# The first self attention's two heads in the two halves of TensorE's rows, with three of four split products and a new order inside a unit

## The chip, the cores and the metric

The kernel runs on one core of a Trainium2 chip. The metric is the device time of one execution in microseconds, from the first to the last instruction of the program with what the launch adds; lower is better. Times of single operations come from one execution recorded by the hardware profiler. TensorE is called PE in rows, with PEld for its weight loads; VectorE is DVE, ScalarE ACT, GpSimd POOL, and SyncE, which here only issues transfers, SP (SPq in a timeline).

## The reference

The program is a decoder of two layers on 4 sequences of 512 positions of width 512: self attention, cross attention on a context, and a mixture of experts, each added to its input, twice. What the change touches is the first self attention, here with the projections left out:

```python
# B=4 sequences, 32 query heads, 8 key heads (4 queries share one), 512 positions, head width 16
qg = q.reshape(b, N_KV, N_GROUPS, s, HEAD_DIM)
scores = jnp.einsum('bkgqd,bkld->bkgql', qg, k) * SCALE
attn = jax.nn.softmax(scores, axis=-1)
out = jnp.einsum('bkgql,bkld->bkgqd', attn, v)
```

## The kernel before

**Phases.** The program runs in phases that are separated by a barrier of all engines: projections (qkv0), the first self attention (attn0), output projection (proj0), cross attention, the first experts, and the same for the second layer. Profile names leave the number of a phase and of a buffer out, so attn in a row is either self attention; the times tell them apart.

**Split products.** An f32 value is held as a high part with few mantissa bits, which TensorE's fast one-pass format keeps exactly, and a low part, the rest. The projections store q and k as `qT_hi`, `qT_lo`, `kT_hi`, `kT_lo` in memory. A score is the sum of hi x hi, hi x lo, lo x hi and lo x lo. The parts are stacked along the contraction, so one matmul sums them: rows 0 to 63 of `q_st` and `k_st` hold 4 x 16 rows, 64 to 95 are zeros, rows 96 and 97 hold in `q_st` the negated maximum, high and low part, and in `k_st` ones.

**A unit** is one key head of one sequence with its four query heads; there are 32. Pass 1 (`pass_1`, L626) makes scores with queries on partitions, 16 matmuls of 96 rows and 512 keys, one for each head and block of 128 queries, into a ring of three banks `s1_ps`; VectorE takes each one's negated maximum (L735). The 128 x 16 maxima are transposed on TensorE (L635), split by VectorE in two short operations (L725, L727), and SyncE copies both parts into rows 96 and 97 of `q_st` (L523). Pass 2 (`pass_2`, L647) makes the scores again with keys on partitions, 16 matmuls of 98 rows, so that the maximum is already subtracted; ScalarE takes the exponential of two matmuls' output at a time (L602) into `probs`. The weighted sum (`weighted_sum`, L665), f32 with 32 columns for each head, is four bursts of four matmuls (eight records), one for each block of keys, into `o_ps`; ScalarE copies it out (L582) and SyncE stores outputs and sums of weights (L547).

**Order.** Each engine has its own program, and they meet by semaphores alone. `pipeline` writes a software pipeline: step s loads unit s (stage 0), runs pass 1 of unit s-1 (stage 1), the transpose of unit s-2 (stage 2), pass 2 and weighted sum of unit s-3 (stage 3) and the copy and store of unit s-4 (stage 4). Four buffers of `q_st`, `k_st` and `v` exist; a loop does four steps in one turn. TensorE's step writes pass-2 and pass-1 matmuls alternately, a burst after every second group and the last at the end of the step. The SyncE program of a step is the maximum rows, then nine loads, then eight stores:

```python
if st.live(2):
    sp.wait_ge(max_ready, t + 1)
    for row, src in ((96, max_hi), (97, max_lo)):   # L523
...
if st.live(0):
    if st.reused(0):
        sp.wait_ge(pv_done, NB * (t - NS) + NB)     # last burst of the unit four back
    ...                                             # L537, L538: q and k, four times; L539: v
if st.live(4):
    sp.wait_ge(o_copied, COPIES * (t + 1))
    ...                                             # L547: 4 outputs, 4 sums
```

Pass 1 waits for its loads, and pass 2 begins with a wait for the maximum rows (`max_in`). GpSimd meanwhile splits the context for a later phase (`context_split`). At the start of the phase ScalarE fills zero rows and rows of ones in all four buffers, ten operations each (L565 to L571), and TensorE's first matmul waits for that.

## Time and profile before

| | us |
|---|---|
| time before, median of 3 runs | 3111.0 (3110.38 to 3117.73) |
| span of the profiled execution | 3119.6 (no time of its own beside it) |
| full units of the first self attention | 192 to 647 |

The spans and starts of rows are microseconds from the first instruction of the profiled execution. A busy matmul can overlap its neighbour: how often one starts tells more than how long it lasts. "Idle before" is time in which the engine stood before the row's first instruction, with what released it.

### The profile page before, as it was taken

To read this page: it belongs to the slowest core of one execution; us is meant where nothing else is said; L and a number is where in the kernel's file an instruction comes from. 1 tells how busy PE (TensorE), PEld (TensorE's weight loads), DVE (VectorE), ACT (ScalarE), POOL (GpSimd) and SP (SyncE) were. 2 spreads that over 40 slices of the span, in tenths; PEclk is the share of its full clock that TensorE was granted. 3 is DMA by queue.
4 is the path that set the end of the run, shared out by engine and by line. 5 is a ranking of instruction groups with operands and counts; after the bars stand their busy time and mean duration, and the time that the engine had idled before them with its cause. 6 is when DMAs were issued, how large, how long until landed. Compare 5 with 4: busy or idle time off the path is not lost. (4 is left out here: it accounts for less than half of the span.)

```text
span 3119.6 us, 44408 instructions
## 1 busy us (share of the span) xinstructions
PE 2360.3 (76%) x12912; PEld 1731.4 (56%) x12912; DVE 1925.7 (62%) x3088; ACT 1236.1 (40%) x1768; POOL 883.2 (28%) x562
## 2 busy tenths in 40 slices
PE   5679989967688832399989956599963942599899
PEld 4534434435455511388879945466653731488798
DVE  5457767727588875688843347567724663477644
ACT  2245555542322211487841113233431210588621
POOL 1240000002000044299951102000015233588721
PEclk9879999989799955699999978699986965799999
DMA  3383333327344442444323223423245140466443
GB/s 121 112 194 74 56 54 54 59 59 250 113 125 128 114 176 29 128 152 134 122 95 104 96 92 93 107 70 86 62 142 179 64 156 14 137 217 196 144 141 105
DMA packets 275164, 355.14 MB, mean 114 GB/s; under 512 B 86825, under 2 KB 157769, under 8 KB 271209
## 3 DMA queue, kind: packets, MB, share of 16 engines
q1 hardware_dynamic: 212840, 272.66, 30.0%
q0 software_dynamic: 19200, 60.08, 5.9%
q10 hardware_dynamic: 43008, 20.98, 2.3%
q8 instruction: 59, 0.97, 0.1%
q14 instruction: 57, 0.46, 0.0%
HBM read 362.40 MB, written 108.15 MB: 151 GB/s over the span
## 5 line engine op out<-in xcount | busy, mean ns | idle before, releaser
L735 DVE TENSOR_REDUCE attn_neg_max<-attn_s_ps 128x1 f32<-128x512 f32 (+3 forms) x768 | 441.4, 615 | 187.6 <-PE attn_s_ps L626 103.1
L602 ACT ACTIVATE attn_probs<-attn_st_ps 128x1024 f32<-128x1024 f32 (+3 forms) x384 | 338.8, 916 | 368.2 <-PE attn_st_ps L647 194.1
L626 PE MATMUL attn_s_ps<-attn_k_st,attn_q_st 96*128 96x512 f32 (+3 forms) x768 | 306.9, 434 | 74.4 <-issue 23.2
L647 PE MATMUL attn_st_ps<-attn_q_st,attn_k_st 98*128 98x512 f32 (+3 forms) x768 | 300.4, 426 | 7.0 <-ACT attn_probs L602 6.7
L647 PEld LDWEIGHTS attn_st_ps<-attn_q_st,attn_k_st 98*128 98x128 f32 x768 | 146.6, 192 | 189.3 <-issue 139.9
L626 PEld LDWEIGHTS attn_s_ps<-attn_k_st,attn_q_st 96*128 96x128 f32 x768 | 152.0, 201 | 147.0 <-issue 73.4
L2041 DVE TENSOR_TENSOR ffn0experts_up_lo<-ffn0experts_up_raw,ffn0experts_up_hi 128x1408 fp32r<-128x1408 f32 x80 | 189.8, 2372 | 40.8 <-ACT ffn0experts_up_hi L1937 40.8
L979 POOL MEMSET proj_ones<- 128x2 f32 x2 | 0.2, 96 | 745.5 <-POOLq L111 745.5
L665 PE MATMUL attn_o_ps<-attn_probs,attn_v 128*32 128x512 f32 (+3 forms) x1536 | 185.2, 554 | 31.2 <-ACT attn_probs L602 29.4
L2041 DVE TENSOR_TENSOR ffn1experts_up_lo<-ffn1experts_up_raw,ffn1experts_up_hi 128x1024 fp32r<-128x1024 f32 x96 | 141.8, 1478 | 85.9 <-ACT ffn1experts_up_hi L1937 85.9
L1930 POOL TENSOR_TENSOR ffn0experts_dn_lo<-ffn0experts_dn_raw,ffn0experts_dn_hi 128x1536 fp32r<-128x1536 f32 x40 | 186.8, 4670 | 18.4 <-ACT ffn0experts_dn_hi L1970 16.5
L1930 POOL TENSOR_TENSOR ffn1experts_dn_lo<-ffn1experts_dn_raw,ffn1experts_dn_hi 128x1024 fp32r<-128x1024 f32 x48 | 136.5, 2843 | 38.5 <-ACT ffn1experts_dn_hi L1970 38.5
L626 PE MATMUL cross_s_ps<-cross_k_st,cross_q_st 128*128 128x512 f32 (+1 forms) x256 | 93.0, 453 | 71.3 <-DMA cross_v<-in_ctx_slices 40.5
L1937 ACT ACTIVATE ffn1experts_up_hi<-ffn1experts_up_raw 128x1024 fp32r<-128x1024 f32 x96 | 101.4, 1058 | 83.7 <-DMA ffn1experts_up_raw<-in_w_up 83.7
L392 POOL TENSOR_TENSOR qkv_q_cos<-qkv_qkv,qkv_cos 128x640 f32<-128x640 f32 x32 | 51.7, 1616 | 283.0 <-ACT qkv_qkv L339 283.0
L735 DVE TENSOR_REDUCE cross_neg_max<-cross_s_ps 128x1 f32<-128x512 f32 x128 | 84.6, 661 | 65.3 <-PE cross_s_ps L626 65.2
L602 ACT ACTIVATE cross_probs<-cross_st_ps 128x1024 f32<-128x1024 f32 x64 | 65.4, 1024 | 130.4 <-PE cross_st_ps L647 130.4
L1937 ACT ACTIVATE ffn0experts_up_hi<-ffn0experts_up_raw 128x1408 fp32r<-128x1408 f32 x80 | 110.2, 1378 | 16.0 <-DMA ffn0experts_up_raw<-in_w_up 16.0
L704 DVE RECIPROCAL cross_inv<-cross_o_sb 64x128 f32<-64x128 f32 x128 | 115.4, 925 | 1.1
L665 PE MATMUL cross_o_ps<-cross_probs,cross_v 128*128 128x512 f32 x256 | 115.3, 593 | 0.4 <-ACT cross_probs L602 0.4
L626 PEld LDWEIGHTS cross_s_ps<-cross_k_st,cross_q_st 128*128 128x128 f32 (+1 forms) x256 | 53.1, 218 | 94.3 <-DMA cross_v<-in_ctx_slices 49.0
L647 PE MATMUL cross_st_ps<-cross_q_st,cross_k_st 128*128 128x512 f32 (+1 forms) x256 | 99.4, 476 | 0.0
(497 smaller groups left out, 6551.6 us busy)
## 6 DMA issues: line engine op xcount, KB each, us to landing
ffn0experts_up_raw<-in_w_up SPq DMA_DIRECT2D x40, 1408.0 KB
ffn1experts_up_raw<-in_w_up SPq DMA_DIRECT2D x48, 1024.0 KB
ffn0experts_dn_raw<-in_w_down SPq DMA_DIRECT2D x40, 768.0 KB
ffn1experts_dn_raw<-in_w_down SPq DMA_DIRECT2D x48, 512.0 KB
ffn_y<-ffn1experts_y SPq DMA_DIRECT2D x48, 256.0 KB
ffn_y<-ffn0experts_y SPq DMA_DIRECT2D x40, 256.0 KB
qT_hi<-qkv_qT_hi ACTq DMA_DIRECT2D x32, 256.0 KB
qT_lo<-qkv_qT_lo ACTq DMA_DIRECT2D x32, 256.0 KB
```

Source lines behind the costliest of these rows:

```text
L392: pool.tensor_tensor(q_cos[q][:, :].rearrange("p (g f) -> p g f", f=half), qkv[q][:, 0:NQK].rearrange("p (g f) -> p g f", f=half), cos[:, ...
L602: act.activation(probs[buf][:, :, q0:S], st_ps[g % 2][:, :, q0:S], ACT.Exp, scale=a.scale).then_inc(exp_ready, 1)
L626: mm = pe.matmul(out[:, 0:keys], q_st[n][p][0:rows, h, qt * P:(qt + 1) * P], k_st[n][p][0:rows, 0:keys], start=n == 0, stop=n == last and ...
L647: mm = pe.matmul(out[:, q0:S], k_st[n][p][0:rows, kc * P:(kc + 1) * P], q_st[n][p][0:rows, h, q0:S], start=n == 0, stop=n == last and not ...
L665: mm = pe.matmul(out[MV * h:MV * h + MV, q0:S], lhsT, src[:, q0:S], start=kc == 0, stop=kc == KC - 1)
L704: dve.reciprocal(inv[:, cols], sum_sb[p][:, cols] if banked else o_sb[p][VW:2 * VW, cols]).then_inc(fin_step, 1)
L735: dve.tensor_reduce(neg_max[p % 2][:, col:col + 1], s1_ps[g % RING][:, 0:keys], AX.X, ALU.max, negate=True).then_inc(s1_read, 1)
L979: pool.memset(ones[:, :], 1.0).then_inc(ones_set, 1)
L1930: pool.tensor_tensor(dn_lo[p][:, :, :], dn_raw[p][:, :, :], dn_hi[p][:, :, :].bitcast(F32), ALU.subtract).then_inc(dn_lo_ready, 1)
L1937: act.activation(hi[:, chunks, :], raw[:, chunks, :], ACT.Copy).then_inc(up_hi_ready, 1)
L2041: dve.tensor_tensor(lo[:, chunks, :], raw[:, chunks, :], hi[:, chunks, :].bitcast(F32), ALU.subtract).then_inc(up_lo_ready, 1)
```

## The change

The first self attention gets a phase function of its own, `paired_attention_phase`; the second self attention and the cross attention keep `attention_phase`. The lo x lo product is left out, so a score's contraction is 48 rows (pass 1) and 50 with the two maximum rows (pass 2). Partitions 0 to 49 hold one head and 64 to 113 a second: r in the code is this half. A pass-2 group is the two halves' matmuls into the two banks of one `st_ps`, and a pass-1 pair is two matmuls into two banks of the ring. High and low parts of q and k are now slices of one tensor, and one load writes 32 rows that hold q's high part twice, row by row. `q_st` has two heads (hp) along its free axis. The transposed maxima go to `o_ps`, not to a bank of the ring; `probs` has eight buffers. ScalarE fills only the ones beside v, and SyncE copies the rows of ones. A step's weighted sum is three bursts at groups 4, 5 and 7 and the last one at group 1 of the next step; the transpose stands at group 3. In a SyncE step the loads now come first, then the stores, and the maximum rows (four transfers) last.

```diff
+def paired_attention_phase(nc, name, qT, kT, v_dram, attnT, sums, ident_dram, side_job=None):
...
+    HD, KVH, KC, NS, RING = 16, 8, S // P, 4, 3
+    units, scale = B * KVH, HD ** -0.5
+    ROWS, TOP = 3 * HD, 3 * HD + 2
+    NP = 2 * KC
+    G1 = 2 * NP
+    BANK = [g % RING for g in range(G1 - 1)] + [1]
+    NB = KC
...
+    def reads_before(g):
+        if g == G1 - 1:
+            return g - 1
+        if g >= RING:
+            return g - RING + 1
+        return (-3, 0, -1)[g]
...
+            sp.dma_start(ident[:, :], ident_dram).then_inc(consts_in, 16)
+            sp.wait_ge(ones_set, 1)
+            for p in range(NS):
+                for r in range(2):
+                    sp.dma_start(k_st[p][64 * r + ROWS:64 * r + TOP, :].bitcast(F32), ones[0:2, :]).then_inc(ones_in, 16)
+            def step(st):
+                if st.live(0):
+                    t, p = st.item(0), st.slot(0)
+                    if st.reused(0):
+                        sp.wait_ge(st_ready, NP * (t - NS) + NP)
+                        sp.wait_ge(pv_done, NB * (t - NS) + NB - 1)
+                    batch, kv = bass.ds(t // KVH, 1), t % KVH
+                    keys = kT[:, batch, bass.ds(kv * HD, HD), :].rearrange("n b d t -> d n (b t)")
+                    for r in range(2):
+                        def queries(part):
+                            heads = qT[part:part + 1, batch, bass.ds(kv * 4 * HD, 4 * HD), :].rearrange("o b (h a d) t -> d (o b a) h t", a=2, d=HD)
+                            return heads[:, r:r + 1, :, :].rearrange("d o h t -> d (o h) t")
+                        for hp in range(2):
+                            sp.dma_start(q_st[p][64 * r:64 * r + 2 * HD, hp, :].bitcast(F32),
+                                         queries(0)[:, hp:hp + 1, :].to_broadcast([HD, 2, S])).then_inc(loaded[p], 16)
+                        sp.dma_start(q_st[p][64 * r + 2 * HD:64 * r + ROWS, :, :].bitcast(F32), queries(1)).then_inc(loaded[p], 16)
+                        sp.dma_start(k_st[p][64 * r:64 * r + 2 * HD, :].bitcast(F32), keys).then_inc(loaded[p], 16)
+                        sp.dma_start(k_st[p][64 * r + 2 * HD:64 * r + ROWS, :].bitcast(F32), keys[:, 0, :]).then_inc(loaded[p], 16)
+                    if st.reused(0):
+                        sp.wait_ge(pv_done, NB * (t - NS) + NB)
+                    sp.dma_start(v[p][:, :, 0:HD], v_dram[bass.ds(t // KVH * S, S), bass.ds(kv * HD, HD)].rearrange("(c p) d -> p c d", p=P)).then_inc(loaded[p], 16)
+                if st.live(4):
+                    t, p = st.item(4), st.slot(4)
+                    sp.wait_ge(o_copied, t + 1)
+                    for h in range(4):
+                        sp.dma_start(rows_of(t, attnT, h * HD, HD), o_sb[p][32 * h:32 * h + HD, :]).then_inc(stored[p], 16)
+                        total = sums[bass.ds(t // KVH, 1), bass.ds(t % KVH * 4 + h, 1), :].rearrange("b r t -> (b r) t")
+                        sp.dma_start(total, o_sb[p][32 * h + HD:32 * h + HD + 1, :]).then_inc(stored[p], 16)
+                if st.live(2):
+                    t, p = st.item(2), st.slot(2)
+                    sp.wait_ge(max_ready, t + 1)
+                    for r in range(2):
+                        for n, src in enumerate((max_hi, max_lo)):
+                            row = 64 * r + ROWS + n
+                            sp.dma_start(q_st[p][row:row + 1, :, :].bitcast(F32).rearrange("o h (c t) -> o (h c) t", t=P),
+                                         src[p][NP * r:NP * r + NP, :].bitcast(F32)).then_inc(max_in[p], 16)
...
+            act.wait_ge(ones_set, 1)
+            for p in range(NS):
+                act.activation(v[p][:, :, HD:2 * HD], ones[:, 0:KC * HD].rearrange("p (c d) -> p c d", d=HD), ACT.Copy).then_inc(filled, 1)
...
+            def pass_2(st, g):
+                t, p = st.item(3), st.slot(3)
+                if g == 0:
+                    pe.wait_ge(max_in[p], 64 * st.uses(3))
+                if st.reused(3) or NP * t + g >= 2:
+                    pe.wait_ge(exp_ready, NP * t + g - 1)
+                kc, hp = divmod(g, 2)
+                for r in range(2):
+                    half = slice(64 * r, 64 * r + TOP)
+                    mm = pe.matmul(st_ps[g % 2][:, r, :], k_st[p][half, kc * P:(kc + 1) * P], q_st[p][half, hp, :], start=True, stop=True)
+                mm.then_inc(st_ready, 1)
+            def pass_1(st, pair):
+                t, p = st.item(1), st.slot(1)
+                if pair == 0:
+                    pe.wait_ge(loaded[p], 16 * N_LOADS * st.uses(1))
+                hp, qt = divmod(pair, KC)
+                for r in range(2):
+                    g = 2 * pair + r
+                    half = slice(64 * r, 64 * r + ROWS)
+                    before = reads_before(g)
+                    if before > 0 or not st.first(1):
+                        pe.wait_ge(s1_read, G1 * t + before)
+                    pe.matmul(s1_ps[BANK[g]][:, :], q_st[p][half, hp, qt * P:(qt + 1) * P], k_st[p][half, :],
+                              start=True, stop=True).then_inc(s1_ready, 1)
+            def transpose_max(st):
+                t, p = st.item(2), st.slot(2)
+                pe.wait_ge(s1_read, G1 * (t + 1))
+                if st.live(4):
+                    pe.wait_ge(o_copied, st.item(4) + 1)
+                pe.transpose(o_ps[0:G1, 0:P], neg_max[p % 2][:, :], ident[:, :]).then_inc(max_ps_ready, 1)
+            def weighted_sum(st, stage, kc):
+                t, p = st.item(stage), st.slot(stage)
+                pe.wait_ge(exp_ready, NP * t + 2 * kc + 2)
+                if kc == 0:
+                    if not st.first(stage):
+                        pe.wait_ge(o_copied, t)
+                    if st.live(2):
+                        pe.wait_ge(max_ready, st.item(2) + 1)
+                for h in range(4):
+                    mm = pe.matmul(o_ps[32 * h:32 * h + 32, :], v[p][:, kc, :], probs[2 * kc + h // 2][:, h % 2, :],
+                                   start=kc == 0, stop=kc == KC - 1)
+                mm.then_inc(pv_done, 1)
+            def step(st):
+                for g in range(NP):
+                    if st.live(3):
+                        pass_2(st, g)
+                    if st.live(1):
+                        pass_1(st, g)
+                    if g == 1 and st.live(4):
+                        weighted_sum(st, 4, KC - 1)
+                    if g == T_AT and st.live(2):
+                        transpose_max(st)
+                    if g in PV_AT and st.live(3):
+                        weighted_sum(st, 3, PV_AT.index(g))
+            pipeline(pe, units, 4, step, NS)
...
-    qT = [scratch(f"qT_{part}", [B, D, S]) for part in ("hi", "lo")]
-    kT = [scratch(f"kT_{part}", [B, KV, S]) for part in ("hi", "lo")]
+    qT_both, kT_both = scratch("qT", [2, B, D, S]), scratch("kT", [2, B, KV, S])
+    qT, kT = [qT_both[n] for n in range(2)], [kT_both[n] for n in range(2)]
...
-    attention_phase(nc, "attn0", self_attention(*qT, *kT, v, 16, False), ident, None, head_rows(attnT, 16, sums),
-                    side_job=context_split(ctx_rows, *ctx_split))
+    paired_attention_phase(nc, "attn0", qT_both, kT_both, v, attnT, sums, ident, side_job=context_split(ctx_rows, *ctx_split))
```

The order of SyncE's instructions in the first step of the loop, before: maximum rows, then loads (an ISA row computes an address in registers).

```order
L523 DMA attn_q_st_2<-attn_max_hi 1x16x128
L523 DMA attn_q_st_2<-attn_max_lo 1x16x128
L532 ISA
L537 ISA x2
L537 DMA attn_q_st_0<-qT_hi 16x4x512
L538 ISA
L538 DMA attn_k_st_0<-kT_hi 16x512
L537 DMA attn_q_st_0<-qT_hi 16x4x512
L538 DMA attn_k_st_0<-kT_lo 16x512
L537 DMA attn_q_st_0<-qT_lo 16x4x512
L538 DMA attn_k_st_0<-kT_hi 16x512
L537 DMA attn_q_st_0<-qT_lo 16x4x512
```

The same place in the changed program. The step starts with the loads, of another shape (32x1x512 writes 32 rows).

```order
L822 ISA
L830 ISA x2
L830 DMA attn_q_st<-qT 32x1x512
L830 ISA
L830 DMA attn_q_st<-qT 32x1x512
L832 ISA
L832 DMA attn_q_st<-qT 16x2x512
L833 ISA
L833 DMA attn_k_st<-kT 32x1x512
L834 DMA attn_k_st<-kT 16x512
L830 ISA
L830 DMA attn_q_st<-qT 32x1x512
```

Of the q and k loads ten stand where eight stood, and six of the nine after the first have an address computation ahead of them where one of seven had. At the end of the changed step, after the last store, SyncE has these rows.

```order
L844 DMA sums<-attn_o_sb 1x512
L847 REGISTER_ALU
L851 DMA attn_q_st<-attn_max_hi 1x8x128
L851 DMA attn_q_st<-attn_max_lo 1x8x128
L851 DMA attn_q_st<-attn_max_hi 1x8x128
L851 DMA attn_q_st<-attn_max_lo 1x8x128
```

Four maximum rows stand at the end of the step where two stood at its start. On TensorE, one step of before, from its first pass-2 matmul (L647) with transpose (L635), pass 1 (L626) and bursts (L665):

```order
L647 MATMUL attn_st_ps<-attn_q_st_1,attn_k_st_1 128x512
L635 MATMUL attn_s_ps<-attn_ident,attn_neg_max 16x128
L647 MATMUL attn_st_ps<-attn_q_st_1,attn_k_st_1 128x512
L626 MATMUL attn_s_ps<-attn_k_st_3,attn_q_st_3 128x512 x2
L647 MATMUL attn_st_ps<-attn_q_st_1,attn_k_st_1 128x512
L626 MATMUL attn_s_ps<-attn_k_st_3,attn_q_st_3 128x512
L647 MATMUL attn_st_ps<-attn_q_st_1,attn_k_st_1 128x512
L626 MATMUL attn_s_ps<-attn_k_st_3,attn_q_st_3 128x512
L647 MATMUL attn_st_ps<-attn_q_st_1,attn_k_st_1 128x512 x2
L626 MATMUL attn_s_ps<-attn_k_st_3,attn_q_st_3 128x512 x2
L647 MATMUL attn_st_ps<-attn_q_st_1,attn_k_st_1 128x512
```

and one step of the changed program from its start (L903 is pass 2, L917 pass 1, L936 a burst, L925 the transpose; x2 are the two halves):

```order
L903 MATMUL attn_st_ps<-attn_q_st,attn_k_st 128x512 x2
L917 MATMUL attn_s_ps<-attn_k_st,attn_q_st 128x512 x2
L903 MATMUL attn_st_ps<-attn_q_st,attn_k_st 128x512 x2
L917 MATMUL attn_s_ps<-attn_k_st,attn_q_st 128x512 x2
L936 MATMUL attn_o_ps<-attn_probs,attn_v 32x512 x4
L903 MATMUL attn_st_ps<-attn_q_st,attn_k_st 128x512 x2
L917 MATMUL attn_s_ps<-attn_k_st,attn_q_st 128x512 x2
L903 MATMUL attn_st_ps<-attn_q_st,attn_k_st 128x512 x2
L917 MATMUL attn_s_ps<-attn_k_st,attn_q_st 128x512 x2
L925 MATMUL attn_o_ps<-attn_ident,attn_neg_max 16x128
L903 MATMUL attn_st_ps<-attn_q_st,attn_k_st 128x512 x2
```

Two pass-2 and two pass-1 matmuls alternate now; the burst of the unit before is behind the second group, and the transpose has moved from behind the first pass-2 matmul to behind the fourth group.

## Rows read from the trace of the kernel before

**Rows 1.** Busy time of the engines in stretches: PE, PEld, DVE, ACT, POOL, clock, DMA, GB/s

```profile
168.40:190.00 21.60, 19.83 (x34) 9.43 (x34) 19.36 (x34) 1.07 (x1) 10.19 (x8) 0.50 0.71 207
192.00:647.00 455.00, 409.35 (x1943) 184.91 (x1946) 320.17 (x538) 252.76 (x269) 16.66 (x9) 0.99 0.36 70
648.00:673.00 25.00, 18.51 (x93) 6.57 (x97) 0.56 (x2) 16.73 (x18) 0.00 (x0) 1.00 0.05 12
```

**Rows 2.** Timeline of the phase's start and end: start, duration, engine, line

```profile
151.87 0.34 SPq L512 DMA_DIRECT2D attn_ident<-in_ident  x1
...
168.43 9.51 PE L626 MATMUL attn_s_ps<-attn_k_st,attn_q_st 96*128 96x512 f32 x16 [22.79 <-ACT attn_v L571]
...
191.68 1.19 PE L626 MATMUL attn_s_ps<-attn_k_st,attn_q_st 96*128 96x512 f32 x2 [0.30 <-issue]
...
647.90 0.50 PE L647 MATMUL attn_st_ps<-attn_q_st,attn_k_st 98*128 98x512 f32 x1
...
660.88 1.20 PE L647 MATMUL attn_st_ps<-attn_q_st,attn_k_st 98*128 98x512 f32 x4
```

**Rows 3.** Timeline of TensorE inside one full unit

```profile
411.97 0.50 PE L626 MATMUL attn_s_ps<-attn_k_st,attn_q_st 96*128 96x512 f32 x1
412.40 1.07 PE L665 MATMUL attn_o_ps<-attn_probs,attn_v 128*32 128x512 f32 x8
...
413.73 0.40 PE L626 MATMUL attn_s_ps<-attn_k_st,attn_q_st 96*128 96x512 f32 x1
413.98 0.64 PE L647 MATMUL attn_st_ps<-attn_q_st,attn_k_st 98*128 98x512 f32 x2
...
421.56 1.07 PE L665 MATMUL attn_o_ps<-attn_probs,attn_v 128*32 128x512 f32 x8 [0.88 <-ACT attn_probs L602]
```

**Rows 4.** Timeline of VectorE in the same unit

```profile
409.43 4.27 DVE L735 TENSOR_REDUCE attn_neg_max<-attn_s_ps 128x1 f32<-128x512 f32 x7 [0.61 <-PE attn_s_ps L626]
```

**Rows 5.** Groups by line, 250 to 650 us: busy, mean ns, idle before

```profile
L735 DVE TENSOR_REDUCE attn_neg_max<-attn_s_ps 128x1 f32<-128x512 f32 x424 | 268.2, 684 | 65.8 <-PE attn_s_ps L626 65.2
L602 ACT ACTIVATE attn_probs<-attn_st_ps 128x1024 f32<-128x1024 f32 x214 | 210.3, 1022 | 142.3 <-PE attn_st_ps L647 141.0
...
L725 DVE CAST attn_max_hi<-attn_s_ps 16x128 fp32r<-16x128 f32 x27 | 7.5, 279 | 49.6 <-PE attn_s_ps L635 49.6
```

**Rows 6.** Timeline of SyncE's issuing in one full unit

```profile
408.84 0.53 SPq L523 DMA_DIRECT2D attn_q_st<-attn_max_hi  x1
409.43 0.58 SPq L523 DMA_DIRECT2D attn_q_st<-attn_max_lo  x1
410.55 0.36 SPq L537 DMA_DIRECT2D attn_q_st<-qT_hi  x1
411.18 0.34 SPq L538 DMA_DIRECT2D attn_k_st<-kT_hi  x1
411.62 0.37 SPq L537 DMA_DIRECT2D attn_q_st<-qT_hi  x1
...
414.56 0.39 SPq L539 DMA_DIRECT2D attn_v<-v  x1
415.43 2.07 SPq L547 DMA_DIRECT2D attnT<-attn_o_sb  x4
417.75 1.70 SPq L547 DMA_DIRECT2D sums<-attn_o_sb  x4
```

**Rows 7.** SyncE's waits, 250 to 650 us: total, times, longest

```profile
SPq L523 <- DVE attn_max_lo L727: 121.6, 27, 10.6
```

**Rows 8.** Timeline of TensorE in the first projection, 256-column matmuls

```profile
41.92 0.28 PE L378 MATMUL qkv_kv_ps<-qkv_w_lo,qkv_xT_hi 128*128 128x256 f32 x1
42.04 0.28 PE L378 MATMUL qkv_kv_ps<-qkv_w_hi,qkv_xT_lo 128*128 128x256 f32 x1
```

**Rows 9.** Issues by line, 150 to 700 us: KB each, us to landing

```profile
attn_k_st<-kT_hi SPq DMA_DIRECT2D x64, 32.0 KB, 3.5
...
inverses<-proj_inv_sb SPq DMA_DIRECT2D x1, 256.0 KB, 2.0
```

97 lines of the change are left out of this document (added).

## The prediction

> **What bounds it now.** I began with the busy shares by stretch [rows 1]. The first self attention's full units run from 192 to 647 us with TensorE busy 409 of 455 us (90%), VectorE 70%, ScalarE 56%, clock 0.99. Thirty units lie between the first pass-1 matmul of the third one, at 191.7, and the first matmul after the last, at 647.9 [rows 2]: 15.2 us each. Nothing outside this phase is edited; the question is what its unit becomes.
>
> TensorE's order of time inside a unit [rows 3] shows a matmul of either pass every 0.25 us (413.73, 413.98) and a burst of eight weighted-sum records that moves its neighbours apart by 1.76 us (411.97 to 413.73), so a burst costs 1.76 - 2 x 0.24 = 1.28. Thirty-two matmuls and four bursts are 7.7 + 5.1 = 12.8 us; the rest is the transposed maximum and waits such as the 0.88 us for the last exponential. TensorE is the bound, its waits included.
>
> Next I asked how far down the others let it go. VectorE's reductions follow each other every 0.61 us (seven in 4.27) [rows 4], and the two short operations on the maxima take 0.28 each with a gap [rows 5]: 16 x 0.61 + 2 x 0.3 = 10.4 us. ScalarE is busy 16.73 us for the two units of the drain [rows 1], 8.4 each; its exponentials are 210.3 us for 214, 0.98 each [rows 5]. The queue that an engine table does not show is SyncE's [rows 6]: from the first maximum row at 408.84 to the end of the stores at 419.45 it issues for 10.6 us without a break, then waits for the next maxima, 121.6 us in 27 waits, 4.5 each [rows 7]. It is two thirds full.
>
> **The change, TensorE.** Half of the score rows go (48 and 50 in place of 96 and 98), and two heads lie at partitions 0 and 64. If the halves run side by side, a pair takes one matmul's time. Bounds: 0.24 (one matmul) and 0.48 (two) [rows 3]. The weight loads do not prevent 0.24: in the projection a load and a 256-column matmul go by every 0.12 us [rows 8], so two loads fit. I take 0.24, because the burst shows four 32-column tiles at work together: eight records of some 0.6 us each in 1.07 us [rows 3]. That is a split by columns; no row shows one by rows. Sixteen pairs are 3.8 us, four bursts 5.1, with the transpose and its neighbours 0.4: 9.3 us.
>
> The Trainium skill ("TensorEngine Tiling (Array Packing)", Key Properties) says that changing the tiling mode drains the engine, which speaks against mixing 64-row pairs with 32-column bursts. Here the trace has that drain already in the 1.28 us of a burst, and the count of bursts stays four; by the rule the sum is unchanged.
>
> **The change, SyncE.** Everything that a unit issues, from the pitches of [rows 6]. A load whose address is computed first starts 0.63 after the one ahead (410.55 to 411.18), one without 0.45. The order list shows ten q and k loads, six of the nine gaps with such a computation: 6 x 0.63 + 3 x 0.46 = 5.2. Then the v load 0.62 + 0.07 for one more register operation; v to the first store 0.87; eight stores to their end 4.0; register operation and gap 0.1; four maximum rows in place of two, 4 x 0.59 = 2.35; to the next first load 0.54 + 0.1. Sum S = 13.9 us against 10.6. This is over every engine's need, so the queue becomes the bound. The unseen price is that of the loads which write 32 rows from 16: it lies between 0.33 us (k, 0.34) and 0.58 us (a maximum row). I take the 0.37 of the q loads, the same tensor pair and row length.
>
> **The ring through it.** In the new order SyncE's loads come first and wait for the third weighted sum of the unit four back, the last thing TensorE does in its step; the maximum rows are issued last, and TensorE's next step begins with a wait for them. Queued behind SyncE's wait are v, stores and maxima; behind TensorE's wait are both passes, hence all of VectorE. One SyncE turn (S), a landing (A) and one TensorE step (D) then span two units: T = max(S, (S + A + D) / 2). A: a store-like transfer lands 2.0 us after issue, a load 3.5 [rows 9]; with nothing heavy ahead of the small rows I take 2.0, or 1.4 after its issue ends. D: 0.8 to the first reduction (a pass-2 pair's 0.24, then a matmul's 0.40 and the hand-over); 14 reductions and the maxima must pass before the last pass-1 matmul, 14 x 0.61 + 0.6 = 9.1; VectorE now stands 65.2 us in 27 units for pass 1, 2.4 per unit or 0.6 per burst [rows 5], three of them 1.5 to 1.8; last pair and burst 1.5. D = 13.0. T = max(13.9, (13.9 + 1.4 + 13.0) / 2 = 14.15); I take 14.1. ScalarE and VectorE need 8.4 and 10.4 and are covered; freed of this ring a step would be some 12.9.
>
> **Sum.** Full units: 30 x (15.2 - 14.1) = 33 us gained. Start: TensorE first waited 22.79 us, released by ScalarE's fills, until 168.43 [rows 2]. They shrink from forty operations to four. In their place SyncE, whose first issue stands at 151.87, waits 0.7 for the ones, issues eight rows of them (8 x 0.46 = 3.7) and eleven loads (5.8), to 162.1, and the last lands 3.5 later [rows 9], at 165.6: 3 us earlier. Two VectorE-paced steps of 16 x 0.6 follow without the old turn between them and end near 185.5 where the third began at 191.7: 6 us in all. Drain: the last two units without pass 1 took 13.0 each (647.90 to 660.88 [rows 2]) for 8.4 of ScalarE work. Each exponential pair waits there for four pass-2 matmuls and a burst, 4 x 0.24 + 1.28; with pairs at 0.24 that wait halves, and I take 9.5 each, between 8.4 and 13.0: 7 us. Together 33 + 6 + 7 = 46 us. The profiled execution spans 3119.6 us, 8.6 over the median of the runs; both fall alike. 3111 - 46 = **3065 us**. Byte traffic is no term: a unit's loads shrink from 672 to 608 KB, and the DMA engines are 0.36 busy [rows 1].
>
> **Rivals.**
> 1. *The halves run one after another* (17%). For it: no row shows rows split, and these are 4-byte operands. A pair costs 0.48, D grows by eight pass-2 pairs, 1.9 us, to 14.9; T = (13.9 + 1.4 + 14.9) / 2 = 15.1, start 6 and drain 2: about 3100. TensorE's own list, 12.8 and waits, agrees.
> 2. *SyncE does not pace it* (13%): the extra loads or maximum rows issue faster than costed. Then D alone, T = 12.9: 30 x 2.3 + 13 = 82, 3030 us. Against it: the 0.53 and 0.58 of the present maximum rows. The Trainium skill ("DMA: Bandwidth & Descriptors", Issuing engines are not separate DMA queues) calls the time to initiate a transfer usually small relative to the transfer, which would give this result; the trace has 10.6 us of issuing in a unit of 15.2.
> 3. *Dearer issue* (11%). If the four 32-row loads cost 0.58, S = 14.7 and the time is 3083. If all ten did, S = 16.0: 30 x 0.8 - 13 = 11 us slower, 3122. It turns the sign once S passes 15.6.
> 4. *Slower by the clock* (6%). TensorE would be busy 9.3 of 14.1 us, with a pause at each step's start. At 0.5 clock its pairs and bursts double, D is about 17.5, T = 16.4: 3111 + 36 - 13 = 3134. It decides the sign if over six tenths of the stage runs so ((15.6 - 14.1) / (16.4 - 14.1)). Against it: the drain now is busy 18.5 of 25 us, 74%, and was granted 1.00. For it: the start, with one matmul per 0.6 us, was granted 0.50 [rows 1, 2].
>
> **How the numbers follow.** The forecast has 50% (3050 to 3080), rivals 17, 13, 11 and 6%, and 3% for none of them. The range reaches to rival 2 below and to rival 1 and the milder half of 3 above: 3025 to 3105. 0.3% is 9 us, about what a measurement here tells from no change. Faster: 50 + 13, most of rival 1 (13) and half of 3 (4): 80%. Same 9%, slower 11%.
>
> **What would show it.** In the profile after: SyncE's wait for maxima gone from 4.5 us to near none, its loads starting as its maximum rows end; TensorE idle 1 us or more at each step's first pass-2 pair, released by a DMA; pairs of one pass starting together and the next pair 0.24 us later; a unit of 14.1 us; VectorE idle 3 to 4 us per unit; clock at 1.00. Wrong if pairs stand 0.48 apart, if SyncE still waits over 1 us for maxima, if a 32-row load takes over 0.5 us, or if the stage shows stretches at 0.5 clock.

## The result and the profile after

The changed kernel takes 3170.4 us (median of 4 runs, 3164.3 to 3171.6) against 3112.6 of the kernel before on the same chip (four runs, one more than the 3111.0 at the start rests on): 1.6% slower, ratio 1.0162 [1.0141, 1.0184]. The forecast was 3065 (3025 to 3105), with 11% on slower. The direction was wrong.

Three stretches of the phase, cut at the same places as [rows 2]: from TensorE's first matmul to the third unit, the thirty full units, and the drain. The columns are those of [rows 1]: PE, PEld, DVE, ACT, POOL, clock, DMA, GB/s.

```profile
168.50:202.60 34.10, 19.50 (x37) 8.80 (x39) 19.96 (x34) 0.00 (x0) 9.94 (x7) 0.50 0.76 228
202.60:694.90 492.30, 399.17 (x1934) 146.84 (x1930) 313.99 (x539) 249.84 (x269) 16.63 (x9) 0.79 0.21 56
694.90:722.90 28.00, 18.90 (x114) 4.88 (x114) 1.72 (x4) 17.15 (x20) 0.07 (x1) 0.92 0.07 16
```

The full units take 492.3 us, 16.4 each, against 15.1 measured in the same way before; TensorE's clock is 0.79 in them and was 0.99. TensorE is busy for 399 us, hardly less than the 409 of [rows 1], with half the score rows: what the halves saved came back as matmuls at half clock, and for 93 us of the stretch TensorE is idle.

TensorE's timeline holds both sides of the story (start, duration, engine, line; in brackets the idle time before a row and what ended it):

```profile
415.36 0.50 PE L903 MATMUL attn_st_ps<-attn_q_st,attn_k_st 50*128 50x512 f32 x2
415.70 0.39 PE L917 MATMUL attn_s_ps<-attn_k_st,attn_q_st 48*128 48x512 f32 x2
415.93 0.39 PE L903 MATMUL attn_st_ps<-attn_q_st,attn_k_st 50*128 50x512 f32 x2
416.17 0.39 PE L917 MATMUL attn_s_ps<-attn_k_st,attn_q_st 48*128 48x512 f32 x1
416.88 0.50 PE L917 MATMUL attn_s_ps<-attn_k_st,attn_q_st 48*128 48x512 f32 x1 [0.32 <-DVE attn_neg_max L973]
417.30 1.06 PE L936 MATMUL attn_o_ps<-attn_probs,attn_v 128*32 128x512 f32 x8
...
427.39 1.06 PE L936 MATMUL attn_o_ps<-attn_probs,attn_v 128*32 128x512 f32 x8
432.38 0.79 PE L903 MATMUL attn_st_ps<-attn_q_st,attn_k_st 50*128 50x512 f32 x2 [3.92 <-DMA attn_q_st<-attn_max_lo]
...
435.10 1.93 PE L936 MATMUL attn_o_ps<-attn_probs,attn_v 128*32 128x512 f32 x8
```

Two matmuls of a pair (x2) lie within 0.39 us and the next pair starts 0.23 to 0.24 later (415.70, 415.93, 416.17): the halves run side by side. The step that begins at 415.36 does its last work with the burst at 427.39, whose end is 13.1 us after its start. Then TensorE stands until the maximum rows land, and starts again with pairs of 0.79 and a burst of 1.93 us, which took 1.06 at full clock.

SyncE's timeline of the same step answers to [rows 6]:

```profile
415.92 1.47 SPq L830 DMA_DIRECT2D attn_q_st<-qT  x2
417.69 0.34 SPq L832 DMA_DIRECT2D attn_q_st<-qT  x1
418.31 0.58 SPq L833 DMA_DIRECT2D attn_k_st<-kT  x1
419.00 0.53 SPq L834 DMA_DIRECT2D attn_k_st<-kT  x1
419.71 1.32 SPq L830 DMA_DIRECT2D attn_q_st<-qT  x2
...
423.26 0.40 SPq L837 DMA_DIRECT2D attn_v<-v  x1
424.14 0.37 SPq L842 DMA_DIRECT2D attnT<-attn_o_sb  x1
...
427.95 0.23 SPq L844 DMA_DIRECT2D sums<-attn_o_sb  x1
428.29 0.76 SPq L851 DMA_DIRECT2D attn_q_st<-attn_max_hi  x1
429.11 0.66 SPq L851 DMA_DIRECT2D attn_q_st<-attn_max_lo  x1
429.82 0.63 SPq L851 DMA_DIRECT2D attn_q_st<-attn_max_hi  x1
430.50 0.63 SPq L851 DMA_DIRECT2D attn_q_st<-attn_max_lo  x1
431.74 1.47 SPq L830 DMA_DIRECT2D attn_q_st<-qT  x2
```

From first load to first load are 15.8 us without a break, where the prediction had 13.9. The waits of 300 to 640 us, which hold 20.4 units (326 of VectorE's reductions, 16 a unit; total, times, longest):

```profile
DVE attn_neg_max L973 <- PE attn_s_ps L917: 130.6, 82, 5.4
...
PE attn_st_ps L903 <- DMA attn_q_st<-attn_max_lo: 25.4, 12, 3.9
...
SPq L830 <- PE attn_o_ps L936: 17.6, 10, 2.6
```

SyncE stands 17.6 / 20.4 = 0.9 us per unit and issues in the other 15.8 (a unit is 16.7 in this stretch, 16.4 over all thirty); VectorE, which stood 2.4 us per unit [rows 5], stands 6.4.

**The phase's accounts**, from its first SyncE issue, in both profiled executions: the third unit begins at 39.8 before and 48.2 after (+8.4); thirty units, up to the last pass-1 matmul, take 454.0 and 492.3 (+38.3); the drain, from there to the next phase's first load, 33.8 and 28.0 (-5.8). That is +40.9 of the 49.0 us between the spans; 2.5 more lie ahead of the phase and 5.6 behind it, in code that is the same. The medians are 57.8 apart, since the profiled execution of before was 8.6 above its median. These last 17 us are no effect of a step that I can name: 17 runs of the kernel before on one chip spread from 3106 to 3130.

### The profile page after: what moved, and what is told of

Read it like the earlier page. It is cut to its first block and busy times, and to the rows that moved or that the text cites. A ratio compares the mean times of both kernels' runs of the same rounds, so it can differ in the third digit from the quotient of the medians.

```text
span 3168.6 us, 44716 instructions
## 1 busy us (share of the span) xinstructions
PE 2349.0 (74%) x12912; PEld 1692.1 (53%) x12912; DVE 1920.9 (61%) x3088; ACT 1218.1 (38%) x1732; POOL 880.1 (28%) x561
## 5 line engine op out<-in xcount | busy, mean ns | idle before, releaser
L973 DVE TENSOR_REDUCE attn_neg_max<-attn_s_ps 128x1 f32<-128x512 f32 x512 | 322.3, 682 | 210.2 <-PE attn_s_ps L917 209.8
L885 ACT ACTIVATE attn_probs<-attn_st_ps 128x1024 f32<-128x1024 f32 x256 | 254.8, 1024 | 293.0 <-PE attn_st_ps L903 292.2
L917 PE MATMUL attn_s_ps<-attn_k_st,attn_q_st 48*128 48x512 f32 x512 | 185.5, 519 | 64.4 <-DVE attn_neg_max L973 37.8
L936 PE MATMUL attn_o_ps<-attn_probs,attn_v 128*32 128x512 f32 x1024 | 174.6, 760 | 17.4 <-DVE attn_max_lo L963 15.5
L903 PE MATMUL attn_st_ps<-attn_q_st,attn_k_st 50*128 50x512 f32 x512 | 145.5, 563 | 44.4 <-DMA attn_q_st<-attn_max_lo 43.0
L735 DVE TENSOR_REDUCE attn_neg_max<-attn_s_ps 128x1 f32<-128x128 f32 (+3 forms) x256 | 118.2, 480 | 83.8 <-PE attn_s_ps L629 81.2
L903 PEld LDWEIGHTS attn_st_ps<-attn_q_st,attn_k_st 50*128 50x128 f32 x512 | 59.8, 229 | 199.8 <-issue 134.7
L917 PEld LDWEIGHTS attn_s_ps<-attn_k_st,attn_q_st 48*128 48x128 f32 x512 | 89.4, 240 | 127.1 <-DVE attn_neg_max L973 92.6
L602 ACT ACTIVATE attn_probs<-attn_st_ps 128x1024 f32<-128x1024 f32 (+3 forms) x128 | 87.2, 705 | 172.0 <-PE attn_st_ps L650 171.2
L626 PE MATMUL cross_s_ps<-cross_k_st,cross_q_st 128*128 128x512 f32 (+1 forms) x256 | 91.3, 446 | 73.0 <-DMA cross_v<-in_ctx_slices 41.2
L626 PE MATMUL attn_s_ps<-attn_k_st,attn_q_st 96*128 96x128 f32 (+3 forms) x256 | 99.3, 410 | 30.9 <-DMA attn_v<-v 14.1
L665 PE MATMUL cross_o_ps<-cross_probs,cross_v 128*128 128x512 f32 x256 | 115.4, 593 | 0.4 <-ACT cross_probs L602 0.4
```

The lines of the kernel that those rows point to most:

```text
L626: mm = pe.matmul(out[:, 0:keys], q_st[n][p][0:rows, h, qt * P:(qt + 1) * P], k_st[n][p][0:rows, 0:keys], start=n == 0, stop=n == last and ...
L665: mm = pe.matmul(out[MV * h:MV * h + MV, q0:S], lhsT, src[:, q0:S], start=kc == 0, stop=kc == KC - 1)
L735: dve.tensor_reduce(neg_max[p % 2][:, col:col + 1], s1_ps[g % RING][:, 0:keys], AX.X, ALU.max, negate=True).then_inc(s1_read, 1)
L885: act.activation(probs[g][:, :, :], st_ps[g % 2][:, :, :], ACT.Exp, scale=scale).then_inc(exp_ready, 1)
L903: mm = pe.matmul(st_ps[g % 2][:, r, :], k_st[p][half, kc * P:(kc + 1) * P], q_st[p][half, hp, :], start=True, stop=True)
L917: pe.matmul(s1_ps[BANK[g]][:, :], q_st[p][half, hp, qt * P:(qt + 1) * P], k_st[p][half, :], start=True, stop=True).then_inc(s1_ready, 1)
```

## Experiments

Their times stand in one table. Unit, third unit and drain are taken from each trace as in the accounts above; the clock is that of 250 to 600 us. Each ratio is to the kernel before on the same chip: its median there was 3125.7 for 1 to 4, 3120.9 for 5 to 8 and 3124.1 for 9 to 11, so between these groups compare ratios, not times.

| kernel | us | ratio [95%] | third unit | unit | drain | clock |
|---|---|---|---|---|---|---|
| before | 3112.6 | 1 | 39.8 | 15.1 | 33.8 | 1.00 |
| after | 3170.4 | 1.0162 [1.0141, 1.0184] | 48.2 | 16.4 | 28.0 | 0.79 |
| 1 stores on GpSimd | 3111.7 | 0.9945 [0.9922, 0.9968] | 49.0 | 14.2 | 32.3 | 0.91 |
| 2 filler matmuls | 3214.5 | 1.0281 [1.0253, 1.0309] | 47.2 | 17.8 | 28.8 | 0.83 |
| 3 loads of 16 rows | 3156.4 | 1.0104 [1.0078, 1.0129] | 49.7 | 15.6 | 28.1 | 0.83 |
| 4 before, 12 stores more | 3168.1 | 1.0144 [1.0115, 1.0174] | 39.8 | 16.4 | 38.2 | 0.95 |
| 5 = 1 and 3 | 3105.1 | 0.9935 [0.9918, 0.9953] | 50.8 | 13.9 | 32.2 | 0.92 |
| 6 = 5, pass 2 twice | 3108.0 | 0.9945 [0.9926, 0.9965] | 49.6 | 14.3 | 32.7 | 0.98 |
| 7 maxima before stores | 3137.0 | 1.0046 [1.0028, 1.0064] | 47.3 | 15.5 | 28.1 | 0.81 |
| 8 = 5, ones later | 3091.2 | 0.9897 [0.9878, 0.9916] | 33.5 | 14.3 | 32.3 | 0.90 |
| 9 ones later alone | 3157.4 | 1.0126 [1.0099, 1.0152] | 35.5 | 16.7 | 27.4 | 0.77 |
| 10 = 3, 7 and 9 | 3102.9 | 0.9940 [0.9924, 0.9955] | 33.9 | 14.5 | 26.5 | 0.89 |
| 11 = 8, maxima first | 3273.8 | 1.0490 [1.0466, 1.0514] | 47.2 | 19.7 | 32.3 | 0.68 |

**1. The eight stores leave SyncE.**

```diff
 SyncE, stage 4:
-    for h in range(4):
-        sp.dma_start(rows_of(...), o_sb...)
-        sp.dma_start(total, o_sb...)
 GpSimd, after the side job:
+    for h in range(4):
+        pool.dma_start(rows_of(...), o_sb...)
+        pool.dma_start(total, o_sb...)
```

> The changed kernel with the eight stores of a unit issued by GpSimd instead of SyncE. Queue theory (SyncE's turn of 15.8 us paces the unit of 16.6 us, and the long wait for the maximum rows lowers the clock as a consequence): the turn falls by 4.4 to 11.4 us, the ring (11.4 + 1.3 + 13) / 2 = 12.9, so a unit of about 13 us, the clock at 1.00 in the stage, the wait for the maximum rows near nothing, and 3170 - 30 x 3.6 = about 3060 us. Clock theory (48-row pairs in themselves are too little work and drop the clock to 0.5 whatever the queue does): the unit stays at or above 16 us, the half-clock share stays near 40%, time 3155 to 3175.

Measured 3111.7. TensorE hardly waits for a maximum row any more (once from 250 to 600 us, 0.5 us); SyncE waits for TensorE, as its waits from 300 to 600 us show:

```profile
SPq L830 <- PE attn_o_ps L939: 48.8, 22, 2.6
SPq L822 <- PE attn_st_ps L906: 13.4, 11, 1.8
```

With the same work on TensorE, VectorE and ScalarE, the 57.8 us over the kernel before have become 14.0 below it, 72 us. With the stores out of SyncE's queue the loss is gone: the queue was its cause. The time is still 52 us above the 3060 that the queue theory gave. The clock is 0.91 and not 1.00, so the unit is 14.2 and not 13, and the third unit still begins at 49.0. The units are 13.0 or 13.1 us long where the clock is full and 14.5 to 15.7 where part of them runs at half.

**2. Filler against the clock.** Twelve matmuls whose output nobody reads stand ahead of TensorE's wait for the maximum rows (and behind its wait for the bank that they write).

```diff
+    for n in range(12):
+        pe.matmul(st_ps[0][:, 0, :], k_st[p][0:ROWS, 0:P], k_st[p][0:ROWS, :], ...)
     pe.wait_ge(max_in[p], 64 * st.uses(3))
```

> The changed kernel with 12 matmuls of 48 rows that nobody reads ahead of TensorE's wait for the maximum rows, in each step from the fourth on. Queue theory: they lie in the idle 3 to 4 us, keep the clock at 1.00 and leave the unit at SyncE's own turn of 15.8 us in place of 16.6: 3170 - 25 = about 3145. If the clock alone made the loss, the unit would fall to 13 to 14 us and the time to 3080 to 3100. If TensorE's work mattered, the 2.9 us would be added: above 3200.

Measured 3214.5, which is the third expectation's "above 3200", and the clock rose only from 0.79 to 0.83. The filler lies in the ring itself (a step of TensorE has to end before SyncE's loads go on), so it lengthens what it was to cover. As a test of the clock it says nothing clean; 6 is the better one.

**3. Loads of 16 rows.** Twelve in place of ten, each part of q and k where it is needed; none writes 32 rows (casts and semaphores are left out here).

```diff
+    for n, (qn, kn) in enumerate(((0, 0), (0, 1), (1, 0))):
+        rows = slice(64 * r + n * HD, 64 * r + n * HD + HD)
+        sp.dma_start(q_st[p][rows, :, :], queries(qn))
+        sp.dma_start(k_st[p][rows, :], keys[:, kn, :])
```

> The changed kernel with twelve loads of 16 rows each (q high twice, q low, k high twice, k low, for each half) in place of six of 32 rows and four of 16. Theory that the price hangs on the 32-row shape (0.57 to 0.66 us against 0.37 before): the loads take 12 x 0.46 = 5.5 in place of 7.1 us, the turn 14.2, the unit about 14.9, time about 3120. Theory that every load of this program is dear (0.53 or more whatever its shape): twelve take 7.3 us, the unit stays at 16.6 or grows, time 3170 to 3185.

Measured 3156.4, unit 15.6, where the theory of the 32-row shape gave about 3120 and 14.9. SyncE's timeline:

```profile
416.39 0.36 SPq L831 DMA_DIRECT2D attn_q_st<-qT  x1
417.03 0.33 SPq L832 DMA_DIRECT2D attn_k_st<-kT  x1
417.46 0.37 SPq L831 DMA_DIRECT2D attn_q_st<-qT  x1
418.01 0.32 SPq L832 DMA_DIRECT2D attn_k_st<-kT  x1
...
421.82 0.37 SPq L832 DMA_DIRECT2D attn_k_st<-kT  x1
422.51 0.40 SPq L835 DMA_DIRECT2D attn_v<-v  x1
```

Twelve loads go out in 6.1 us (416.39 to 422.51), ten took 7.3 (415.92 to 423.26), for the same bytes and the same number of rows written over both heads. So the price was in the form of the transfer: 0.56 to 0.67 us for one that writes 32 rows, 0.32 to 0.38 for 16. It is not fixed by the instruction alone: right behind a 32-row load, the q load of 16 rows (L832) takes 0.34 to 0.46 and the k load of 16 rows (L834) 0.53, and their like take 0.32 to 0.38 here. I did not separate form from neighbour further. The turn came down to 14.6 us (the next step's first load is at 430.94), but the unit only to 15.6: the ring is left, and TensorE still waits for maximum rows, 2.6 us at 431.57.

**4. The kernel before with a longer queue.** Twelve more stores of one row in each SyncE step, into memory that nobody reads; everything else as before.

```diff
+    for n in range(EXTRA):
+        sp.dma_start(spare[bass.ds(t * EXTRA + n, 1), :], o_sb[p][row:row + 1, :])
```

> The kernel before with 12 more stores of one row a unit issued by SyncE (12 x 0.49 = 5.9 us, to a tensor nobody reads). Queue theory: the turn goes from 10.6 to 16.5 us, above the unit's 15.0, and paces it: a unit of 16.5, 3111 + 45 = about 3155. If SyncE's issuing does not matter: 3111, a unit of 15.0.

Measured 3168.1, 42 us over the kernel before on this chip, three quarters of what the change costs, without any of its matmuls and with the clock still at 0.95. TensorE's wait from 300 to 600 us:

```profile
PE attn_s_ps L632 <- DMA attn_v<-v: 26.8, 12, 5.6
```

Six such stores go out in 2.32 us, so the queue's 10.6 us become 15.3, not the expected 16.5, and the unit goes from 15.1 to 16.4. The expected time (about 45 us more) was met, but not by its mechanism: the turn does not pace every unit. Most steps still take 14.9 to 15.2 us, and one in four or so takes 17 to 23. That fits a ring of the old order's own (maxima, then loads, then pass 1) with little left in it; no run tests this reading.

**5. Stores on GpSimd and 16-row loads together.**

> Stores issued by GpSimd and twelve 16-row loads, together. SyncE's turn is then about 10 us. Queue theory: the queue is out of the way of a 13 us step, so against the stores-only edit (14.2 us a unit, ratio 0.9945) little is left to win: 13.3 to 14.0 us a unit, ratio 0.985 to 0.993; what remains above 13.0 is the clock, half for 15 to 25% of the time. If the queue still paced the unit, 1.5 us less issuing would give 12.7 us a unit and a ratio below 0.98.

Measured 3105.1. SyncE now stands 4 us per unit (two rows of 300 to 600 us, some 22 units):

```profile
SPq L831 <- PE attn_o_ps L937: 56.4, 22, 2.6
SPq L822 <- PE attn_st_ps L904: 31.7, 22, 3.6
```

Cheaper loads bring little once SyncE waits anyway. Between one transposed maximum and the next, the steps at full clock take 13.0 us, which is the prediction's D to a tenth; those with four tenths of their time at half clock take 15.7, with the same work (busy time of the engines and clock, columns as in [rows 1]):

```profile
394.82:407.84 13.02, 10.53 (x66) 4.04 (x66) 10.49 (x19) 8.35 (x10) 3.88 (x8) 1.00 0.26 60
407.84:423.58 15.74, 13.46 (x65) 4.80 (x66) 10.48 (x19) 8.34 (x10) 3.88 (x8) 0.78 0.21 50
```

TensorE waits for no transfer here, and its longest pause from 250 to 600 us is 0.9 us, yet the clock is 0.92. So part of the half clock comes without the queue.

**6. Each pass-2 pair computed twice**, on top of 5: more work for TensorE, with the same waits.

```diff
-    for r in range(2):
+    for r in (0, 1, 0, 1):
         mm = pe.matmul(st_ps[g % 2][:, r, :], ...)
```

> As the one before, and every pass-2 pair is computed twice into the same banks (8 pairs of 0.24 us a unit, 1.9 us more work for TensorE, which stands idle 3 us a unit there). Clock theory (a TensorE that is busy about 70% is granted half clock now and then, and that costs about 1 us a unit): the half-clock share falls below 5% and the unit becomes 13.0 to 13.5 us, as fast as or faster than without the extra work. If the clock is not what keeps the unit above 13, the extra work only costs: 14.3 us or more a unit, ratio 0.006 higher.

Measured 3108.0. Busy time and clock of 250 to 600 us, first of 5, then of 6:

```profile
250.00:600.00 350.00, 289.14 (x1641) 107.62 (x1637) 263.90 (x453) 210.60 (x227) 96.78 (x200) 0.92 0.24 56
```

```profile
250.00:600.00 350.00, 311.34 (x1995) 134.54 (x1994) 259.00 (x446) 206.16 (x223) 97.16 (x200) 0.98 0.23 55
```

TensorE busy 89% in place of 83%, and the clock at 0.98. Most units now take 14.0 us, about one in six 15.5, where 5 has 13.0 and 15.7 mixed. The expectations split: the half-clock share fell below 5%, as the clock theory said, but the unit is 14.3, as the other said, while the ratio rose by 0.001 and not 0.006. The added work brings the clock back and costs as much as it brings: clock and pauses do hang together here, and filler does not pay.

**7. Maximum rows ahead of the stores** in SyncE's step, nothing else.

> The changed kernel with SyncE's maximum rows issued before the eight stores instead of after; the same 21 or so issues, nothing else. Ring theory (T = max(S, (S + A + D) / 2), S = 15.8): the maximum rows come 4.4 us earlier, the ring term falls to 14.4 and the queue's own turn of 15.8 us is what is left: a unit of 15.8 in place of 16.4, TensorE's wait for the maximum rows is gone and with it part of the half clock, time 15 to 25 us below the changed kernel, ratio about 1.010. If the sum of issuing alone counts and the order does not: no change, ratio 1.016. If the wait before the maximum rows was the whole loss: 13 to 14 us a unit, ratio below 0.99.

Measured 3137.0, unit 15.5, ratio 1.005: more gained than the ring theory's 1.010. SyncE's own waits from 300 to 600 us are two of 0.2 us:

```profile
SPq L830 <- PE attn_o_ps L936: 0.2, 1, 0.2
SPq L837 <- PE attn_o_ps L936: 0.2, 1, 0.2
```

The queue issues without a pause, and the unit is what it has to issue. The clock is 0.81, about that of the change, and costs nothing more: TensorE's slow steps hide behind the queue. TensorE still waits for maximum rows in this stretch, 8.3 us in seven waits, which the theory had gone. So of the 16.4 us, 15.5 to 15.8 are the queue and 0.6 to 0.9 are the ring, which opens when a step runs at half clock.

**8. Rows of ones later**, on top of 5: SyncE issues them at the start of its third step, behind the first two units' loads, and TensorE waits for them at its first pass 2.

```diff
-    sp.wait_ge(ones_set, 1)          # ahead of all steps
-    for p in range(NS): ...          # eight rows
+    if st.turn is None and st.base == 2:
+        sp.wait_ge(ones_set, 1)
+        for p in range(NS): ...
```

> As the first of these four, with SyncE's eight rows of ones issued after the loads of the first three units' start, ahead of the third unit's loads, and waited for before the first pass 2. Start theory (the rows of ones and the slow loads delay the first two units' data; the third unit begins 48 us into the phase against 40 before): first matmul 4 to 5 us earlier, the third unit 3 to 5 us earlier, time 4 to 5 us less than with the ones first. If GpSimd's context copies set the landing of the first loads, nothing changes.

Measured 3091.2, the fastest of all. The third unit begins at 33.5 and not 50.8, 17 us earlier for some 5 us of issuing, where 3 to 5 were expected; the time fell by 14, as the full units of this trace are 0.4 us longer than in 5. Busy time and DMA share early in the phase, in the changed kernel (its phase begins at 154.4) and in this one (147.8), same columns as above:

```profile
170.00:180.00 10.00, 8.15 (x13) 3.69 (x13) 9.00 (x15) 0.00 (x0) 0.00 (x0) 0.50 1.05 333
180.00:190.00 10.00, 5.03 (x11) 2.39 (x11) 4.56 (x8) 0.00 (x0) 5.65 (x2) 0.50 0.39 60
```

```profile
170.00:180.00 10.00, 8.43 (x17) 3.66 (x15) 9.63 (x18) 0.00 (x0) 2.93 (x2) 0.50 0.72 178
180.00:190.00 10.00, 9.83 (x34) 4.46 (x34) 7.91 (x14) 5.12 (x5) 5.77 (x4) 0.50 0.68 235
```

In the changed kernel the loads of the second unit meet the context transfers of the side job while the DMA engines are full (share 1.05), and land late; so do the first maximum rows, 7 us after the last was issued:

```profile
184.61 1.22 PE L917 MATMUL attn_s_ps<-attn_k_st,attn_q_st 48*128 48x512 f32 x3 [6.06 <-DMA attn_v<-v]
...
201.97 0.80 PE L903 MATMUL attn_st_ps<-attn_q_st,attn_k_st 50*128 50x512 f32 x2 [6.72 <-DMA attn_q_st<-attn_max_lo]
```

**9. Rows of ones later, alone**, in the changed kernel.

> The changed kernel with one edit: the eight rows of ones are issued at the start of SyncE's third step, behind the loads of the first two units, and TensorE waits for them before the first pass 2. Theory (the start is late because the ones stand ahead of the loads, so that these fall into the time in which the context transfers of GpSimd fill the DMA engines): the third unit begins some 14 to 17 us earlier, 48 to about 33 us after the phase's first issue, the full units stay at 16.4, time 3154 to 3157 against 3170 of the change. Rival (the start is bound by the clock at half and by VectorE's reductions): no more than the 5 us of the ones' issue comes back, 3165.

Measured 3157.4: the third unit at 35.5, 12.7 us earlier than in the change (14 to 17 were expected, and 3154 to 3157 us). The second unit's pass 1 comes without that wait, and the wait for the maximum rows is shorter:

```profile
172.72 0.86 PE L919 MATMUL attn_s_ps<-attn_k_st,attn_q_st 48*128 48x512 f32 x2 [0.41 <-DVE attn_neg_max L975]
174.30 1.39 PE L919 MATMUL attn_s_ps<-attn_k_st,attn_q_st 48*128 48x512 f32 x3 [0.71 <-DVE attn_neg_max L975]
...
187.26 0.79 PE L905 MATMUL attn_st_ps<-attn_q_st,attn_k_st 50*128 50x512 f32 x2 [2.92 <-DMA attn_q_st<-attn_max_lo]
```

The rival (only the issue's 5 us come back) is out. The DMA engines are nearly as full (share 0.95 from 170 to 180 us), but the second unit's loads no longer meet that. The full units of this trace, an execution of 3166.5 us, were 0.3 us longer each than in the change, at a clock of 0.77.

**10. All on SyncE, mended**: 16-row loads, maxima ahead of the stores, ones later.

> The changed kernel with three edits, all transfers still issued by SyncE: loads of 16 rows, maximum rows ahead of the stores, ones later. Theory: SyncE's turn is 15.2 without the ring's landing; units 15.2 to 15.5, 30 x 1.1 = 33 us less than the change, and 15 us from the start: 3170 - 48 = 3122, within half a percent of the kernel before (ratio 1.000 to 1.005). Rival (the three gains are one and the same wait and do not add): a unit stays at 15.6 and the time at 3130 to 3137.

Measured 3102.9, below both expectations. The v loads of two steps in SyncE's timeline:

```profile
403.00 0.39 SPq L836 DMA_DIRECT2D attn_v<-v  x1
...
417.54 0.39 SPq L836 DMA_DIRECT2D attn_v<-v  x1
```

The queue's turn is 14.5 us and the unit 14.5: without the ring the unit is the queue. I had worked out 15.2 from the turn of 7, though its turn still held the 32-row loads; 3 has 14.6. The gains do add. It is 0.6% faster than the kernel before with no help from another engine.

**11. Maximum rows first**, on top of 8, as in the kernel before: ahead of the loads.

> The kernel with the stores on GpSimd, 16-row loads and later ones, with one more edit: in a SyncE step the maximum rows stand ahead of the loads, as in the kernel before. Theory (with the stores gone the queue is no longer full, so the order in it only decides how long a step waits for the maximum rows): TensorE's wait at its first pass-2 pair falls from over 1 us to near none, units 12.6 to 13.5, time 3070 to 3085. Rival (with the wait gone VectorE paces the step and the clock keeps switching): no measurable change from 3091, because what a step gains it loses at half clock.

Measured 3273.8, which neither theory allowed for. SyncE's wait, 300 to 600 us, and TensorE's step:

```profile
SPq L825 <- DVE attn_max_lo L966: 148.6, 15, 10.2
```

```profile
402.48 0.79 PE L920 MATMUL attn_s_ps<-attn_k_st,attn_q_st 48*128 48x512 f32 x2 [2.84 <-DMA attn_v<-v]
...
422.45 0.59 PE L920 MATMUL attn_s_ps<-attn_k_st,attn_q_st 48*128 48x512 f32 x2 [2.52 <-DMA attn_v<-v]
```

The loads now stand behind the wait for maxima, and the next step's pass 1 behind the loads. Maxima are ready 8.4 us into the step (SyncE issues the first at 410.90), rows and loads go out until 420.7, 9.8 later, and land after 1.8: 20.0 us, the step's length. It is the ring that experiment 4 was read by, here with later maxima and much of it at half clock (0.68). In the new order of bursts loads do better ahead of maxima (14.3 a unit in 8); "the order only decides a small wait" was my error.

## Why the prediction was wrong

**The step that failed is the price of a load's issue.** The prediction took 0.37 us for a load that writes 32 rows, between bounds of 0.33 and 0.58. In the trace they take 0.56 to 0.67, at the upper bound or over it, and the 16-row k load behind them 0.53; from the first load to v are 7.3 us and not 5.9 (5.2 + 0.7). The four maximum rows take 2.8 us to the end of the last, where 4 x 0.59 = 2.35 was counted. Together 1.4 + 0.5 = 1.9, which is all of the 1.9 by which the turn is off (15.8 against 13.9); v to first store (0.88), the stores (4.0) and the gap to the next load (0.6) came out as worked out. The bound was read from rows of 16 and of one partition, and the value chosen was the one nearest in tensor and row length, not in the number of rows written, which is what differs. Rival 3 had the right mechanism but counted four 32-row loads; the order list has six, four of q and two of k. With six at its 0.58, S is 15.2; the k loads behind them and the maximum rows make the rest of 15.8.

**T.** With S = 15.8 the prediction's own formula gives 15.8, already past the 15.6 at which rival 3 said the sign turns. By its own sum this alone is 30 x 0.6 - 13 = 5 us slower, about 3116: the price of issuing takes the whole gain, and what makes it a loss of 58 us comes on top. The ring was right in kind (loads first, maxima last, TensorE behind them: 25.4 us of waits; D = 13.1, A = 1.3 from 431.1 to 432.38). Its size was too small because of the next point.

**The clock, rival 4.** This is the second step that failed. The forecast was 1.00; it is 0.79. The step from 415.36 runs at full clock, the one after a 3.9 us pause does not, and its D is 16.7 (432.38 to 449.08): the formula gives (15.8 + 1.3 + 16.7) / 2 = 16.9 where a step is slow and 15.8 where it is not, and 16.4 was measured over thirty units. Experiments 5 and 6 show that the clock comes back when TensorE has more work and shorter pauses; the 74% at clock 1.00 of the old drain, my argument against, was no guarantee. Rivals 3 and 4 had 11 and 6% as alternatives; they happened together. The queue made the pauses of up to 3.9 us, but it is not the whole cause of the half clock: in 5 there is none of those pauses and the clock is 0.92. The 2.3 us by which a unit is off (16.4 against 14.1) are so 1.7 of queue and 0.6 of ring at half clock, 69 us in thirty units. Of the 105 us between forecast and measurement, some 70 are the units, 14 the start and 1 the drain; the rest are the 17 us without a named cause in the accounts above and rounding.

**Start.** Forecast 6 us earlier, measured 8.4 later. ScalarE's fills did go (TensorE's first matmul at 14.1 of the phase, not 16.6), but the ones rows in front of the loads took 5.1 us for 3.7, and the second unit's loads fell into the time when the DMA engines are full. The prediction called byte traffic no term from an average of 0.36; from 170 to 180 us the share is 1.05. Experiment 9 gives 12.7 us back with that edit alone.

**Drain.** Forecast 7 us less, measured 5.8: right to 1.2.

**Halves.** Side by side, 0.24 a pair, as taken; rival 1 is out. A burst among them still costs 1.28: 416.88 to the next pair at 418.30 is 1.42, less 0.24, and 0.10 more before the pair after. By "TensorEngine Tiling (Array Packing)", Key Properties, of the Trainium skill, a change of mode drains the engine; the count of bursts did not change, and this is again the 1.28 of [rows 3], as forecast.

**SyncE as the bound.** Right, and more so than worked out. Of rival 2 nothing is seen. The Trainium skill ("DMA: Bandwidth & Descriptors", Issuing engines are not separate DMA queues) says that a second issuing engine saves only the sequencer's time, usually small relative to the transfer. For one transfer the trace agrees: a q load of 32 rows holds SyncE for 0.58 us of the 2.2 to its landing. But the 23 transfers of a unit are 15.8 us of its 16.4, and saving a part of that time was worth 72 us in experiment 1.

## What to carry to other kernels

Sum a queue's issue times like an engine's busy time, and where it comes near the step, price each new form of transfer at the dearest neighbour, not the likeliest: here 1.9 us in each of thirty units used up a gain of 1.5%, before half clock and a late start made it a loss. Work taken from the bounding engine leaves pauses in it, and with them TensorE's clock fell here; look at a stretch of both before counting a saving in matmuls at full speed. When a queue's order is changed, write out which waits stand behind each other in both orders: the same four transfers made units of 19.7 us when first and 14.3 when last (11 and 8, stores on GpSimd), and 14.5 in the middle and 15.6 last (10 and 3, all on SyncE).

## What the runs showed of the hardware

- A load of 64 KB that writes 32 partitions holds SyncE for 0.56 to 0.67 us, one of 64 or 32 KB that writes 16 partitions for 0.32 to 0.38. Behind a 32-partition load the same 32 KB load into 16 partitions takes 0.53. A copy of 8 x 512 bytes into one partition takes 0.62 to 0.76, more than the 0.53 and 0.58 of 16 x 512 bytes before [rows 6].
- Two f32 matmuls of 48 or 50 rows at partitions 0 and 64 run together: 0.24 us a pair of 512 columns, 0.42 at half clock (432.97 to 433.39).
- TensorE was at half clock after standing 3.9 us (the burst at 435.10 takes 1.93), but also inside a step whose last pauses were 0.9, 0.3, 0.3, 0.3 and 0.7 us (a burst of 1.94 at 455.92), and it came back within the step (1.06 at 448.09). Steps with the same work took 13.0 us at a granted clock of 1.00 and 15.7 at 0.78 (experiment 5). In the kernel before, with waits such as the 0.88 of [rows 3], the stretch was granted 0.99.
